# A decoder layer on eight cores: another order of the first loads and of VectorE's first operations

**Profile.** How to read it: one execution, slowest core, us unless ns; L and a number is a source line. 1 busy time by engine, 2 the same in 40 slices (tenths; PEclk the granted TensorE clock), 3 DMA queues, 4 the chain that set the end, 5 groups by cost and what they waited for, 6 DMA issues and landing times.

```text
span 260.0 us, 4739 instructions; the slowest of 8 cores (256.9 to 260.0 us)
## 1 busy us (share of the span) xinstructions
PE 207.4 (80%) x1592; PEld 116.2 (45%) x1592; DVE 214.6 (83%) x419; ACT 153.6 (59%) x371; POOL 138.2 (53%) x137
## 2 busy tenths in 40 slices
PE   0156685894988889898898898999989889698963
PEld 0034544462455673554554644465434344244431
DVE  3596999999969998598998967768757999999671
ACT  1357269797388563877897886787632234243330
POOL 4633328356355332245556555485652788887740
PEclk9999999998559999999999999999999999999989
DMA  6999966464929522983333232202110000101003
GB/s 135 298 227 338 174 122 128 118 168 81 217 73 225 90 40 43 119 225 83 82 81 82 66 99 64 61 20 24 21 22 20 0 0 4 40 0 40 3 0 81
DMA packets 41239, 24.16 MB, mean 93 GB/s; under 512 B 26624, under 2 KB 34816, under 8 KB 41216
## 3 DMA queue, kind: packets, MB, share of 16 engines
q1 hardware_dynamic: 41136, 23.73, 41.6%
q10 hardware_dynamic: 80, 0.13, 0.1%
HBM read 16.52 MB, written 1.05 MB: 68 GB/s over the span
## 4 chain that ended last, share of the span: by engine, by line
DVE 38%; PE 24%; issue 11%; POOL 9%; ACT 7%; DMA 6%; SPq 3%; POOLq 1%; DVEq 0%; ACTq 0%
DMA w_raw<-in_w_up_dram 6%; DVE nmx L743 4%; PE psum L1243 4%; PE psum L1303 4%; DVE top L792 3%; DVE w_grid L875 3%; PE psum L1261 3%; POOL w_y L557 3%; DVE w_y L866 3%; DVE d_y L726 3%; POOL iq L601 2%; DVE inter L819 2%; DVE w_top L663 2%; PE psum L1231 2%; POOL inter L601 2%
## 5 line engine op out<-in xcount | busy, mean ns | idle before, releaser
L557 POOL TENSOR_TENSOR w_y<-w_raw,w_r 128x1024 f32<-128x1024 f32 x16 | 30.6, 1911 | 26.1 <-DVE w_r L673 26.1
L1028 ACT ACTIVATE p<-psum,nmx 128x512 f32<-128x512 f32 (+3 forms) x64 | 33.4, 534 | 13.1 <-DVE nmx L743 13.1
L743 DVE TENSOR_REDUCE nmx<-psum 128x2 f32<-128x1024 f32 (+3 forms) x32 | 26.1, 817 | 14.3 <-PE psum L1247 14.3
L1325 PE MATMUL psum<-w_gu,xq_t 128*128 128x512 bf16 x128 | 30.1, 379 | 0.8 <-ACT xq_t L1069 0.8
L1224 PE MATMUL psum<-w_abs,ident_b 128*128 128x512 bf16 x32 | 13.4, 511 | 21.7 <-ACT w_abs L963 21.7
L963 ACT ACTIVATE w_abs<-w_y 128x1024 bf16<-128x1024 f32 x16 | 16.8, 1049 | 21.3 <-POOL w_y L557 21.3
L585 POOL TENSOR_SCALAR d_grid<-d_grid 128x512 bf16<-128x512 bf16 x16 | 9.8, 613 | 35.4 <-DVE d_grid L734 35.4
L1243 PE MATMUL psum<-k_sb,q_sb 32*128 32x512 f32 (+3 forms) x128 | 25.9, 480 | 0.3 <-DVE w_grid L875 0.3
L663 DVE TENSOR_REDUCE w_top<-w_raw 128x32 f32<-128x1024 f32 x16 | 19.4, 1214 | 7.6 <-DMA w_raw<-in_w_up_dram 7.5
L1261 PE MATMUL psum<-ident,p 128*128 128x128 f32 x160 | 23.3, 276 | 2.7 <-DVE pt L755 2.4
L1077 ACT ACTIVATE silu<-psum 128x512 f32<-128x512 f32 x16 | 9.6, 597 | 23.0 <-PE psum L1325 23.0
(11 more groups left out here) (108 smaller groups left out, 498.0 us busy)
## 6 DMA issues: line engine op xcount, KB each, us to landing
w_raw<-in_w_gate_dram SPq DMA_DIRECT2D x16, 256.0 KB, 4.3
w_raw<-in_w_up_dram SPq DMA_DIRECT2D x16, 256.0 KB, 4.8
d_raw<-in_w_down_dram SPq DMA_DIRECT2D x16, 256.0 KB, 3.1
x_in<-in_x_dram SPq DMA_DIRECT2D x4, 256.0 KB, 8.9
wq_sb<-in_wq_t_dram SPq DMA_DIRECT2D x1, 1024.0 KB, 14.9
wo_sb<-in_wo_t_dram SPq DMA_DIRECT2D x1, 1024.0 KB, 6.7
out_dram<-x_res SPq DMA_DIRECT2D x7, 128.0 KB, 2.3
wkv_sb<-in_wkv_t_dram SPq DMA_DIRECT2D x1, 512.0 KB, 11.2
```

The lines of the kernel that those rows point to most:

```text
L557: pool.tensor_tensor(in_blocks(flat(w_y[:, j % 2])), in_blocks(flat(w_raw[:, j % RAW])), spread(w_r[:, j % SCALES], NB), ALU.mult).then_in ...
L743: dve.tensor_reduce(nmx2[:, u, 2 * pr:2 * pr + 2], where(label)[:, :, 0:(qt + 1) * P], AX_X, ALU.max, negate=True).then_inc(S["nmx_ready"], 1)
L1028: ins = act.activation(p2[:, (4 * u + hh) % P2_RING, 0:m], where(label)[:, hh % 2, 0:m], ACT.Exp, bias=nmx2[:, u, hh:hh + 1], accum_out=su ...
L1325: last = pe.matmul(where(label)[:, j, :], xq_t[:, t % 2, c * P:(c + 1) * P], w_gu[:, j, c, m * CH:(m + 1) * CH], start=(c == 0), stop=(c = ...
```

**Old kernel.**

| what | before |
|---|---|
| median of 3 runs | 272.38 us (262.85 to 275.73) |
| the profiled execution's own time | 262.25 us |
| its span (first to last instruction, slowest core) | 260.0 us |
| VectorE busy | 214.6 us, 83% |
| TensorE busy | 207.4 us, 80% |
| ScalarE busy | 153.6 us, 59% |
| GpSimd busy | 138.2 us, 53% |
| DMA, mean over the span | 93 GB/s |
| DMA, 0 to 25 us | 245 GB/s |
| VectorE busy, 0 to 25 us | 15.58 us |
| VectorE busy, 25 to 37 us | 11.81 us |
| granted clock of TensorE, 65 to 78 us (0.95 or more in every other stretch that was read) | 0.53 |

**Reference program.**

```python
x = x + dilated_attention(layernorm(x))        # segments of 128, every second row of a segment per head
x = x + cross_attention(layernorm(x), ctx, Wq, Wkv, Wout)     # 16 heads of 32, causal
xn = layernorm(x)
gate = q_act(xn) @ q_w(w_gate).T
up = q_act(xn) @ q_w(w_up).T
x = x + q_act(silu(gate) * up) @ q_w(w_down).T
```

**Change tried.** SyncE's first loads come in another order: x is loaded by single tiles, the first two of them between the first weight tiles, and the context, the weights of the key/value and query projections and the other two tiles of x are issued behind the refills of steps 0, 1 and 3. The first gate tile and the first up tile have a semaphore each, and are reduced, scaled, made positive and copied to PSUM as two halves. VectorE takes the moments of the first tile of x ahead of the second weight tile; it takes the maxima of the second weight tile behind the first rounding and those of the third behind the first scaling back. GpSimd's first square root and ScalarE's first normalisation come ahead of the second weight tile.

```diff
...
@@ -313,7 +313,7 @@
             "scale_x", "x_scaled", "q8x_ready", "xq_ready",
             "silu_ready", "scales_ready", "scaled_ready", "q8_ready", "iq_ready", "last_iq_ready")
         S = {name: sem(name) for name in signals}
-        x_loaded = [sem(f"x_loaded{a}") for a in range(2)]
+        x_loaded = [sem(f"x_loaded{t}") for t in range(T)]
         w_loaded = [sem(f"w_loaded{a}") for a in range(RAW)]
         d_loaded = [sem(f"d_loaded{a}") for a in range(D_RAW)]
 
@@ -324,17 +324,17 @@
         wd_dram = w_down.rearrange("(r p) (j c) -> j p r c", p=P, c=P)
 
         def load_gate_up(eng, j):
-            eng.dma_start(w_raw[:, j % RAW, 0, :], wg_dram[j]).then_inc(w_loaded[j % RAW], 16)
+            eng.dma_start(w_raw[:, j % RAW, 0, :], wg_dram[j]).then_inc(
+                S["first_gate_loaded"] if j == 0 else w_loaded[j % RAW], 16)
             eng.dma_start(w_raw[:, j % RAW, 1, :], wu_dram[j]).then_inc(w_loaded[j % RAW], 16)
 
         def load_down(eng, k):
             eng.dma_start(d_raw[:, k % D_RAW, :].rearrange("p (r c) -> p r c", r=4),
                           wd_dram[k]).then_inc(d_loaded[k % D_RAW], 16)
 
-        def load_x(eng, a):
+        def load_x(eng, t):
             for e in range(2):
-                eng.dma_start(x_in[e * HALF:(e + 1) * HALF, 2 * a:2 * a + 2, :],
-                              x_dram[e, :, 2 * a:2 * a + 2, :]).then_inc(x_loaded[a], 16)
+                eng.dma_start(x_in[e * HALF:(e + 1) * HALF, t, :], x_dram[e, :, t, :]).then_inc(x_loaded[t], 16)
 
         def flat(ap):
             return ap.rearrange("p a b -> p (a b)")
@@ -490,19 +490,24 @@
             @block.sync
             def _(sp):
 
-                for j in range(2):
-                    load_gate_up(sp, j)
+                load_gate_up(sp, 0)
                 load_x(sp, 0)
+                load_gate_up(sp, 1)
+                load_x(sp, 1)
                 for j in range(2, RAW):
                     load_gate_up(sp, j)
-                sp.dma_start(ctx_in[:], ctx_t).then_inc(S["ctx_loaded"], 16)
-                sp.dma_start(wkv_sb[:], wkv_t).then_inc(S["wkv_loaded"], 16)
-                load_x(sp, 1)
-                sp.dma_start(wq_sb[:], wq_t.rearrange("(c p) n -> p c n", p=P)).then_inc(S["wq_loaded"], 16)
                 for j in range(STEPS - RAW):
 
                     sp.wait_ge(S["wy_ready"], j + 1)
                     load_gate_up(sp, j + RAW)
+                    if j == 0:
+                        sp.dma_start(ctx_in[:], ctx_t).then_inc(S["ctx_loaded"], 16)
+                        load_x(sp, 2)
+                    if j == 1:
+                        sp.dma_start(wkv_sb[:], wkv_t).then_inc(S["wkv_loaded"], 16)
+                        load_x(sp, 3)
+                    if j == 3:
+                        sp.dma_start(wq_sb[:], wq_t.rearrange("(c p) n -> p c n", p=P)).then_inc(S["wq_loaded"], 16)
                     if j >= 2:
                         turn_gate_up(sp, j - 2)
                 for k in range(D_RAW):
@@ -569,9 +574,12 @@
                     if part == 1 and 1 <= t <= T:
                         power(pool, 2, t - 1)
 
-                scaled_rows(0)
+                for m, ready, done in ((0, "first_r_half_ready", "first_y_half_ready"), (1, "wr_ready", "wy_ready")):
+                    pool.wait_ge(S[ready], 1)
+                    pool.tensor_tensor(in_blocks(w_y[:, 0, m, :]), in_blocks(w_raw[:, 0, m, :]),
+                                       spread(w_r[:, 0, m * DB:(m + 1) * DB], DB), ALU.mult).then_inc(S[done], 1)
+                power(pool, 1, 0)
                 scaled_rows(1)
-                power(pool, 1, 0)
                 for j in range(STEPS):
                     if j + 2 < STEPS:
                         scaled_rows(j + 2)
@@ -659,7 +667,7 @@
                     return n[0]
 
                 def block_maxima(j):
-                    dve.wait_ge(w_loaded[j % RAW], 32 * (j // RAW + 1))
+                    dve.wait_ge(w_loaded[j % RAW], 32 * (j // RAW + 1) - (16 if j % RAW == 0 else 0))
                     return count(dve.tensor_reduce(w_top[:, j % SCALES], in_blocks(flat(w_raw[:, j % RAW])), AX_X,
                                                    ALU.max, apply_absolute_value=True))
 
@@ -699,7 +707,7 @@
                 def attend(j):
                     t, part = divmod(j, PARTS)
                     if part == 0 and t + 1 < T:
-                        dve.wait_ge(x_loaded[(t + 1) // 2], 32)
+                        dve.wait_ge(x_loaded[t + 1], 32)
                         moments_of(dve, link, x_in[:, t + 1, :], 1, t + 1)
 
 
@@ -850,30 +858,43 @@
 
 
                 link(dve.memset(tmp1[:], 0.0))
-                for j in range(2):
-                    inverse(j, powers(j, block_maxima(j)))
+                for m in range(2):
+                    blocks = slice(m * DB, (m + 1) * DB)
+                    if m == 0:
+                        dve.wait_ge(S["first_gate_loaded"], 16)
+                    else:
+                        dve.wait_ge(w_loaded[0], 16)
+                    done = count(dve.tensor_reduce(w_top[:, 0, blocks], in_blocks(w_raw[:, 0, m, :]), AX_X, ALU.max,
+                                                   apply_absolute_value=True))
+                    dve.wait_ge(S["w_chain"], done)
+                    done = count(dve.tensor_scalar(w_pow[:, 0, blocks].bitcast(I32), w_top[:, 0, blocks].bitcast(I32),
+                                                   EXPONENT, None, ALU.bitwise_and))
+                    dve.wait_ge(S["w_chain"], done)
+                    dve.tensor_scalar(w_r[:, 0, blocks].bitcast(I32), w_pow[:, 0, blocks].bitcast(I32), -1.0,
+                                      inverse_bits(0), ALU.mult,
+                                      ALU.add).then_inc(S["first_r_half_ready" if m == 0 else "wr_ready"], 1)
                 top_done = None
                 dve.wait_ge(x_loaded[0], 32)
                 moments_of(dve, link, x_in[:, 0, :], 1, 0)
                 for j in range(STEPS):
                     later = j + 2 < STEPS
-                    if j == 0:
-                        top_done = block_maxima(2)
                     total = flat(w_y[:, j % 2])
                     magnitude = flat(where(("magnitudes", j)))
                     grid = flat(w_grid[:, j % 2])
                     until_filled(dve, ("magnitudes", j))
                     sum_done = count(dve.scalar_tensor_tensor(out=total, in0=magnitude, scalar=W_FLOOR, in1=total,
                                                               op0=ALU.max, op1=ALU.add))
-                    if later:
+                    if 0 < j and later:
                         pow_done = powers(j + 2, top_done)
-                    else:
+                    elif j:
                         down_pow = powers_down(j + 2 - STEPS, down_top)
                     if j == STEPS - 1:
                         maxima(0, 0)
                     dve.wait_ge(S["w_chain"], sum_done)
                     free(dve.scalar_tensor_tensor(out=grid, in0=magnitude, scalar=W_FLOOR, in1=total,
                                                   op0=ALU.max, op1=ALU.subtract, reverse1=True), ("magnitudes", j))
+                    if j == 0:
+                        inverse(1, powers(1, block_maxima(1)))
                     takes = j % PARTS == 1 and 1 <= j // PARTS <= T
                     if takes:
                         inverted = invert_sums1(j // PARTS - 1)
@@ -888,6 +909,8 @@
                                       ALU.mult).then_inc(S["wgrid_scaled"], 1)
 
 
+                    if j == 0:
+                        pow_done = powers(2, block_maxima(2))
                     if later:
                         inverse(j + 2, pow_done)
                     else:
@@ -1086,8 +1109,11 @@
                     free(act.copy(iq_t[:, i % RING, :], where(label)[:, 0, 0:256].bitcast(BF16)), label)
 
 
-                magnitudes(0)
+                for m, ready, done in ((0, "first_y_half_ready", "first_abs_half_ready"), (1, "wy_ready", "wabs_ready")):
+                    act.wait_ge(S[ready], 1)
+                    act.activation(w_abs[:, 0, m, :], w_y[:, 0, m, :], ACT.Abs, scale=W_STEP).then_inc(S[done], 1)
                 spread_powers(0)
+                normalise_act(act, xn1[:, 0, :], 1, 0)
                 for j in range(STEPS):
                     t, part = divmod(j, PARTS)
                     if part == 0 and 2 <= t < T + 2:
@@ -1096,8 +1122,6 @@
                     if j + 1 < STEPS:
                         magnitudes(j + 1)
                         spread_powers(j + 1)
-                    if j == 0:
-                        normalise_act(act, xn1[:, 0, :], 1, 0)
                     for part_no, (step, _, _) in enumerate(PART_STEPS):
                         if step == j:
                             take_projection(act, part_no)
@@ -1358,7 +1382,11 @@
                         fill_done(last, label)
 
 
-                magnitudes_to_psum(0)
```

(7 more changed lines are left out.)

**After the run.** Slower: a run takes 1.2% more time than it did.

The kernel became slower: its time is 1.0125 of the kernel before, with a 95% interval of 1.0076 to 1.0175. The medians of 13 runs each are 267.59 us (265.28 to 278.87) against 266.60 us (262.13 to 275.73); these two medians also hold runs in which a die ran at a lower clock, and the ratio leaves those out. The profiled execution took 266.53 us.

A forecast was written before the change was run, and what follows sets the result against it. VectorE was taken to set the pace in the stretch touched. Gains of 2.0 us at the start and 2.3 us for the refill, 4.3 us together, off 262.5 gave about 258.2 us, with a range of 255 to 269 us.

The forecast's parts named there:

- 2.0 us at the start: VectorE's second sum, at 18.95 us before, comes about 2.0 us earlier, as the second weight tile's 2.81 us wait is filled.
- a wait for the refill of the first slot: VectorE's third wait for a weight tile, 2.31 us, is gone because other first loads are queued behind the refills.
- the strongest case against itself: Query weights just ahead of a transpose make VectorE's fourth multiply wait some 9.5 us, giving about 268 us; thought much shorter.
- the new wait for the first magnitudes: At the start, a short new VectorE wait for x or the first magnitudes, some 0.4 us by estimate.
- the halves' maxima and powers: At the start, extra small operations for the first tile's halves cost some 0.4 us.
- VectorE is dense behind the first steps: After the first steps VectorE is dense, so nearly all of the 4.3 us gain should reach the end.

**Why the prediction was wrong.**

The main cause of the slowdown is that the 1 MB of query weights was put directly ahead of a DMA transpose for which VectorE soon waits: its fourth multiply (the scaling back of the fourth weight tile) writes the buffer that this transpose reads. In the slowest core's trace the transpose was issued at 26.21 us and landed 9.85 us later, and VectorE stood idle 3.55 us at that multiply; over the eight cores these waits are 2.8 to 4.3 us. With the two issues exchanged, and nothing else, no such wait is over 0.4 us and the kernel takes 0.9966 (0.9925 to 1.0007) of the time before, against 1.0125 (1.0076 to 1.0175) as changed. With the query weights in quarters behind four transposes it is 1.0002.

The forecast was 258.2 us: a base of 262.5, less 2.0 us at the start and 2.3 us for a wait for the refill of the first slot, nearly all of which should reach the end. Step by step:

- The step that failed is the wait for this transpose, which the sum left out. The prediction named it as the strongest case against itself and put it at some 9.5 us, then held it for much shorter, since less would be queued ahead, and gave it no term. Less was queued ahead: the load took 9.3 us instead of 14.9, and the multiply was ready at 32.6 us (36.18 less 3.55) instead of the 30.6 assumed. But what was left was 3.55 us, somewhat over a third of the stated price and four fifths of the whole expected gain of 4.3.
- The 2.0 us at the start did not come. On average over the cores the first rounding moved from 13.41 to 8.88 us, but the second only from 19.20 to 19.17. VectorE's idle time before the second rounding did fall, from 5.97 to 3.44 us on average; in the slowest core of each trace from 5.6 us (2.40, 2.81 and 0.40) to 3.4 (1.88 and 1.49). That this is near the forecast is in part luck: the new wait for the first magnitudes, put at 0.4 us, was 1.49 there, and shorter waits for the first tile and for x, which the sum did not count, made up for it. The mis-sized term is VectorE's work. The first multiply took 2.28 us instead of 0.69 on every core, beside a GpSimd operation, and had no term; the halves' maxima and powers came to 2.48 us (0.69, 0.17, 0.17, 0.68, 0.60, 0.17) instead of 1.58 (1.22, 0.18, 0.18), 0.9 us more where 0.4 were allowed. That is 2.5 us more work against 2.5 us less idle.
- The wait for the refill was gone, as forecast, but it had been taken at 2.31 us from the slowest core. On the eight cores of the kernel before it was 1.01, 0.20, 2.31, 0.84, 0.73, 0, 0 and 1.39 us, 0.81 on average, and the mean time from second to third rounding fell by 0.90 us (5.69 to 4.79).
- That VectorE is dense behind the first steps was right, and it carried the loss as it would have carried a gain: from the fifth to the sixteenth rounding both kernels need the same, 60.22 and 60.20 us.

The sum that the traces give is: nothing at the start, 0.9 us from the refill, some 3.4 us lost at the fourth multiply. That is the 2.5 us by which the fifth rounding is later (38.97 against 36.45). At the end of the span it is 2.95 us on average over the cores. So the wait turned the sign, but the gain was mis-sized too: with the wait taken away by the exchange, the kernel comes to about 0.9 us below 262.5 (0.9966 of it), not 4.3, and the interval includes no gain at all. That the predicted range of 255 to 269 us holds the median of 267.59 us is no support for its sum; the upper end came from the counter-case and from the spread of the runs before.

The load order alone cost 0.58% (0.18 to 0.98%), with waits of 1.9 to 3.6 us for the same transpose. The new order of VectorE's operations alone cost 0.25% (from 0.27% faster to 0.77% slower), so whether it costs anything is open. What also stays open is why the kernel with quarters, whose fifth rounding is 1.1 us earlier than before and whose sixteenth is 0.8 us earlier, has the same span; a difference of this size lies within the interval of its ratio.

**What to carry to other kernels.**

Moving a load "behind" something puts it ahead of something else in the same queue: before moving it, write down which transfer is issued next, when its result is due, and how many microseconds of slack it has with the moved bytes in front. Here, in the slowest core of each run, a transpose landed 6.2 to 6.4 us after its issue with the query weights behind it and 9.8 us with the 1 MB ahead of it. A counter-case that has been priced belongs in the sum, at a lower price if there is a reason for one. Also size a wait that is to be removed on all cores, not on the slowest alone, and look at what a moved operation will run beside: here a multiply grew from 0.69 to 2.28 us beside a GpSimd operation.

**What the runs showed of the hardware.**

Some of VectorE's operations beside a GpSimd operation were not slowed in proportion but held until GpSimd was done, as these traces read. In the kernel as changed GpSimd's scaling ran from 12.94 to 14.96 us; the multiply begun at 13.23 ended at 15.51, 0.55 us after it, while the same multiply takes 0.69 us in later steps. In the same trace the powers of the second half, 0.17 us otherwise, ran from 5.52 to 6.12 us beside a GpSimd operation from 5.05 to 6.10. With the maxima of the third tile taken ahead of the clip, GpSimd ran from 13.16 to 15.07 us, the clip begun at 14.12 ended at 15.36 and took 1.24 us instead of 0.43, and the multiply behind it 0.69. The maxima (12.99 to 14.21) ran beside GpSimd in their usual 1.22 us. The Trainium skill, "SBUF — State Buffer", section "Who interferes with whom", says that VectorE and GpSimd share a port pair under an exclusive lock, that the one that comes second is fully blocked, that `tensor_scalar` in its two-port modes contends and so do operations with two SBUF inputs beside a GpSimd operation that reads SBUF, and that `tensor_reduce` on trn2 does not. The clip (a `tensor_scalar`), the multiply (two SBUF inputs) and the maxima (a `tensor_reduce`) agree with it.

A transpose issued behind a plain load on the same queue came behind its bytes: the load of the query weights landed 9.3 us after its issue at 25.74, so near 35.0, and the transpose at 36.06. With the load issued behind it instead, the transpose of the same tile landed 6.2 us after its issue. The Trainium skill, "DMA: Bandwidth & Descriptors", section "Queues, rings and completion order", says that each DMA engine takes the descriptors of a ring in order. The exchange of the two issues, after which no multiply waited over 0.4 us for a transpose, agrees with it.
